# Spline tables copied by two engines, cells as bytes, router loaded early, and a reworked second attention

### What does this kernel compute?

```python
h = tokens(x)                                     # patches @ W, positions, class rows
h = h + attention8(layernorm(h))                  # 8 heads, causal
# experts: the best 2 of 8 for each token
logits = ln(h) @ router_w.T + router_b
topk_val, topk_idx = top_k(logits, 2)
h = h + sum_k softmax(topk_val)[k] * expert[topk_idx[k]](ln(h))
# second attention: one head of width 128
q, k, v = split(ln(h) @ w_qkv, 3)
h = h + softmax(q @ k.T * 128**-0.5) @ v
# spline layer: each token goes to one of 64 tiles, by signs
xf = layernorm(ln(h)) * gamma + beta
tidx = nearest tile of sign(xf) to sign(Wd.mean(axis=1)), by cluster
hn = sigmoid(Wd[tidx] @ xf)
idx = clip(int(hn * 16), 0, 15)                   # cell, 0 to 15
hs = base[tidx, :, idx] + slope[tidx, :, idx] * (hn * 16 - idx)
h = h + ln(h) + (Wu[tidx] @ hs) * scale[tidx]
```

### Which lines change?

Spline loop: two of a turn's four table copies go to GpSimd, as 32-bit words; ScalarE makes the other two, at the start of its turn rather than at the end. Cells are stored, spread and tested as bytes, no longer as bf16. Routing: the router's weights are loaded in the first stage; three tiles are transposed into one bank, copied at once and scored a trio later; the product of the list step goes from GpSimd to VectorE. The sums over the down weights, which give the tiles' signs, move with their 4 MB load from the second attention to the expert loop. Second attention: GpSimd only takes the power; VectorE adds epsilon and refines the root. The class rows' output is computed turned and transposed once at the end, in place of two transfers.

```diff
 # spline loop
-        at = ring("at", [P, N], BF16)
-        src = ring("cells", [P, QS, N], BF16)
+        at = ring("at", [P, N], U8)
+        src = ring("cells", [P, QS, N], U8)
...
+            def take_tables(p):          # gpsimd
+                z = p % RING
+                ts = tiles_of(mybir.EngineType.Pool, p)
+                pool.wait_ge(s_look, p * 2 + 2)
+                for b in range(PAIR):
+                    pool.tensor_copy(table[b][z][:].rearrange("p q n c -> p (q n c)").bitcast(U32),
+                                     tables[:, ts[b]].rearrange("p q n c u -> p (q n c u)").bitcast(U32))\
+                        .then_inc(s_tab, 1)
...
                 if p + AHEAD + 3 < QUADS:
                     gather(p + AHEAD + 3)
+                if p + 2 < QUADS:
+                    take_tables(p + 2)
...
             def take_tables(p, z):       # scalar
                 ts = tiles_of(mybir.EngineType.Activation, p)
                 act.wait_ge(s_look, p * 2 + 2)
-                for b in range(QUAD):
+                for b in range(PAIR, QUAD):
                     nc.scalar.copy(table[b][z][:]...)
...
             def step(p, z, turn, known):
                 back = known is None or p > 0
+                if there(p, 2, known):
+                    take_tables(p + 2, z(2))
                 if back:
                     turned(p - 1, z(-1))
...
                 if there(p, AHEAD, known):
                     store_cells(p + AHEAD, z(AHEAD))
-                if there(p, 2, known):
-                    take_tables(p + 2, z(2))
 # routing
-                sp.dma_start(router[:], a["router"]).then_inc(s_router, 16)
...
-                    pool.tensor_tensor(holds[n % 2][:, :, 1, :], at_column[n % 2][:],
+                    dve.tensor_tensor(holds[n % 2][:, :, 1, :], at_column[n % 2][:],
...
 # experts, for each block from the ninth on
+                def sum_wd(b):
+                    n = b - EBLOCKS // 5
+                    if n >= 0:
+                        now = slice(n * EACH, (n + 1) * EACH)
+                        dve.wait_ge(s_wd, 16)
+                        dve.tensor_reduce(wd_sum[:, now], wd[:, now, :], AX_X, ALU.add).then_inc(s_sums, 1)
 # second attention
-                rsqrt_steps(pool, ch, mv[:, :, 1], minus_half[:], veps[:], newton[:], rstd[:]).then_inc(s_rstd, 1)
+                pool.tensor_tensor(newton[:], veps[:], minus_half[:], ALU.pow).then_inc(s_root, 1)
...
+            def refine(u):
+                dve.wait_ge(s_root, u + 1)
+                ch.step(dve.tensor_tensor(rstd[:], newton[:], newton[:], ALU.mult))
+                ch.step(dve.tensor_tensor(rstd[:], rstd[:], veps[:], ALU.mult))
+                ch.step(dve.tensor_scalar(rstd[:], rstd[:], -0.5, 1.5, ALU.mult, ALU.add))
+                ch.step(dve.tensor_tensor(rstd[:], rstd[:], newton[:], ALU.mult))
...
-                now = slice(g * EACH, (g + 1) * EACH)
-                ch.mark(dve.tensor_reduce(wd_sum[:, now], wd[:, now, :], AX_X, ALU.add))
...
-                    mm = nc.tensor.matmul(ps_c[0:CLS, i * D:(i + 1) * D], probsT[0:SEQ, i, 0:CLS], values,
+                    mm = nc.tensor.matmul(ps_c[:, i * CLS:(i + 1) * CLS], values, probsT[0:SEQ, i, 0:CLS],
...
-            for c in range(CLS):
-                sp.dma_start(o_cls_rows[c::CLS, :], o_cls[c:c + 1, :, :]).then_inc(s_rows, 16)
...
+            nc.tensor.transpose(ps_c[:, 0:P], oT_cls[:].rearrange("p i c -> p (i c)"), ident[:]).then_inc(s_rows, 1)
```

More of the change, by code:

```diff
@@ L33 @@
 U32 = mybir.dt.uint32
+U8 = mybir.dt.uint8
 AX_X = mybir.AxisListType.X
@@ L98, in tile_statistics, with patch_attention @@
         ch.mark(ch.eng.bn_stats(stats[:, t, :], x[:, t, :]))
-def patch_attention(nc, resid, ident, a, tables, unit_mask, s_turns, token_stats):
+def patch_attention(nc, resid, ident, a, routing, tables, unit_mask, s_turns, token_stats):
     with ExitStack() as ctx:
@@ L307, in _ @@
             norm_scale(2)
-            pool.wait_ge(s_w2, 16)
+            pool.wait_ge(s_w2, 48)
             pool.wait_ge(s_xn, 1)
@@ L433, in _ @@
                 act.dma_start(dst, src).then_inc(s_w, 16)
-            act.dma_start(b_out[:], row_bc(a["bo"])).then_inc(s_w2, 16)
+            for dst, src in [(b_out[:], row_bc(a["bo"])), (routing[0][:], a["router"]),
+                             (routing[1][:], row_bc(a["router_b"]))]:
+                act.dma_start(dst, src).then_inc(s_w2, 16)
             def norm_transposed(g):
@@ L672, in norm_statistics, with experts @@
                                     op0=ALU.mult, op1=ALU.add)
-def experts(nc, resid, ident, a, s_turns, stats, routed, picks):
+def experts(nc, resid, ident, a, routing, s_turns, stats, wd_sum, routed, picks):
     xn_rows, picked_y = routed
@@ L699, in sem @@
                 return prep.enter_context(nc.semaphore(name))
-            ps_x = [prep.enter_context(nc.psum_tensor(f"ex_ps_x{j}", [P, 512], F32)) for j in range(TRIO)]
+            ps_x = [prep.enter_context(nc.psum_tensor(f"ex_ps_x{b}", [P, 512], F32)) for b in range(2)]
             ps_l = prep.enter_context(nc.psum_tensor("ex_ps_logits", [P, 512], F32))
@@ L705, in experts @@
             ps_list = prep.enter_context(nc.psum_tensor("ex_ps_list", [P, 512], F32))
-            router = sb("ex_router", [P, EXPERTS])
-            rb = sb("ex_router_bias", [P, EXPERTS])
+            router, rb = routing
             mean, var, veps, root, rstd, t0, t1 = (
@@ L711, in experts @@
             xn = sb("ex_xn", [P, TILES, D])
-            xTs = [sb(f"ex_xTs{j}", [P, P]) for j in range(TRIO)]
+            xTs = [sb(f"ex_xTs{b}", [P, TRIO * P]) for b in range(2)]
             logits, second, eq, pick1, pick2 = (
@@ L737, in experts @@
             PIECES = [(k, t) for k in range(PICKS) for t in range(0, TILES, CUT)]
-            s_router = sem("ex_router_loaded")
             s_dve = sem("ex_dve_chain")
@@ L758, in experts @@
             s_part = sem("ex_parts_held")
-            s_tile = sem("ex_tiles_held")
             s_list = sem("ex_list_in_psum")
@@ L764, in _ @@
             def _(sp):
-                sp.dma_start(router[:], a["router"]).then_inc(s_router, 16)
-                sp.dma_start(rb[:], row_bc(a["router_b"])).then_inc(s_router, 16)
                 sp.dma_start(w_all[:], a["expert_w"]).then_inc(s_w, 16)
@@ L798, in _ @@
                 pool.wait_ge(s_const, 11)
[L799 to L802, removed]
-                    pool.tensor_tensor(holds[n % 2][:, :, 1, :], at_column[n % 2][:],
-                                       tile_no[:, k, t:t + CUT, None].to_broadcast([P, CUT, SLOTS]),
-                                       ALU.mult).then_inc(s_tile, 1)
             @block.vector
@@ L817, in _ @@
                                           ALU.subtract, ALU.mult).then_inc(s_xn, 1)
-                dve.wait_ge(s_logit, TILES + TRIO)
+                dve.wait_ge(s_logit, TRIOS)
                 dve.wait_ge(s_const, 11)
-                dve.wait_ge(s_router, 32)
                 def wide(x):
@@ L877, in _ @@
                         dve.wait_ge(s_part, n - 1)
-                        dve.wait_ge(s_tile, n - 1)
+                        dve.wait_ge(s_list, n - 1)
                     dve.tensor_tensor(at_column[n % 2][:], column_no[:, None, :].to_broadcast([P, CUT, SLOTS]),
@@ L881, in _ @@
                                       ALU.is_equal).then_inc(s_column, 1)
[L882 to L886, removed]
+                    ch.mark(dve.tensor_tensor(at_line[n % 2][:], line_no[:, None, :].to_broadcast([P, CUT, P]),
+                                              low[:, k, t:t + CUT, None].to_broadcast([P, CUT, P]), ALU.is_equal))
+                    dve.wait_ge(s_column, n + 1)
+                    ch.sync()
+                    dve.tensor_tensor(holds[n % 2][:, :, 1, :], at_column[n % 2][:],
+                                      tile_no[:, k, t:t + CUT, None].to_broadcast([P, CUT, SLOTS]),
+                                      ALU.mult).then_inc(s_line, 1)
                 dve.wait_ge(s_list, len(PIECES))
@@ L901, in _ @@
                 nc.scalar.activation(root[:], veps[:], ACT.Sqrt).then_inc(s_root, 1)
[L902 to L908, removed]
+                for i in range(TRIOS):
+                    act.wait_ge(s_xT_ps, i + 1)
+                    if i >= 2:
+                        act.wait_ge(s_logit, i - 1)
+                    nc.scalar.copy(xTs[i % 2][:], ps_x[i % 2][:, 0:TRIO * P]).then_inc(s_xT, 1)
                 act.wait_ge(s_dl, 1)
@@ L920, in _, with turn, score @@
             def _(pe):
[L921 to L924, removed]
+                def turn(i):
+                    pe.wait_ge(s_xn, (i + 1) * TRIO)
+                    if i >= 2:
+                        pe.wait_ge(s_xT, i - 1)
+                    for j in range(TRIO):
+                        mm = nc.tensor.transpose(ps_x[i % 2][:, j * P:(j + 1) * P], xn[:, i * TRIO + j, :], ident[:])
+                    mm.then_inc(s_xT_ps, 1)
+                def score(i):
```

(110 more changed lines are left out.)

### What does the profiler show before the change?

The page is one execution under the profiler, slowest core; times in us unless marked ns, Lnnn a source line. Parts: engine busy times, 40 slices in busy tenths (PEclk is TensorE's granted clock), DMA queues, the critical chain, the costliest instruction groups (busy, mean ns, idle before and its releaser), DMA issues. The chain is left out here.

```text
span 1160.8 us, 26275 instructions
## 1 busy us (share of the span) xinstructions
PE 829.2 (71%) x8340; PEld 657.8 (57%) x8340; DVE 685.9 (59%) x1611; ACT 466.3 (40%) x1008; POOL 608.1 (52%) x893
## 2 busy tenths in 40 slices
PE   5999999999965825999539888053377777677750
PEld 5777777777754614999525555031255555555540
DVE  1565665665654494666347776776276566666652
ACT  0333333333333312444213333531356666666651
POOL 2677777777674046777377771404224444444321
PEclk9999999999975556999867888565555555555555
DMA  7432333333200501334621110021588888888875
GB/s 266 167 104 104 124 124 106 104 121 124 83 1 2 202 1 41 92 94 93 166 81 35 32 34 1 2 75 27 137 202 205 198 210 207 207 211 213 186 160 159
DMA packets 94032, 136.46 MB, mean 118 GB/s; under 512 B 12560, under 2 KB 80704, under 8 KB 85152
## 3 DMA queue, kind: packets, MB, share of 16 engines
q1 hardware_dynamic: 69840, 78.13, 21.8%
q10 hardware_dynamic: 15248, 39.52, 14.6%
q0 software_dynamic: 8896, 18.24, 6.5%
HBM read 117.56 MB, written 18.22 MB: 117 GB/s over the span
## 5 line engine op out<-in xcount | busy, mean ns | idle before, releaser
L500 PE MATMUL pa_tokens<-pa_w_patch,pa_x 128*128 128x128 f32 x1216 | 173.9, 288 | 12.5 <-DMA pa_x<-in_x_tail 12.5
L500 PEld LDWEIGHTS pa_tokens<-pa_w_patch,pa_x 128*128 128x128 f32 x1216 | 150.5, 195 | 26.5 <-issue 22.5
L2047 POOL DMA_INDIRECT y_rows<-bl_y,sp_to_row x66 | 65.9, 998 | 173.5 <-ACTq L2170 163.4
L2143 ACT COPY bl_table<-tables 128x768 bf16 x132 | 99.9, 828 | 48.6 <-PE bl_ps_looked_up L2264 34.1
L282 POOL TENSOR_TENSOR tables<-pa_tables_parts,unit_mask 128x256 bf16 (+1 forms) x192 | 115.1, 629 | 4.4 <-POOL pa_tables_parts L277 4.4
L1004 POOL DMA_INDIRECT ex_xring<-xn_rows,ex_from_row x80 | 84.9, 1061 | 28.6 <-issue 23.8
L265 POOL TENSOR_TENSOR pa_probs<-pa_probs,pa_rsum 66x528 f32<-66x528 f32 x64 | 68.8, 1075 | 54.1 <-DVE pa_rsum L386 54.0
L2254 PE MATMUL bl_ps_y<-bl_wu,bl_hsT 128*64 128x128 f32 x264 | 37.0, 434 | 78.6 <-ACT bl_hsT L2157 78.6
L2093 DVE TENSOR_REDUCE bl_looked<-bl_ps_looked_up 128x128 f32<-128x384 f32 x132 | 72.8, 555 | 28.3 <-PE bl_ps_looked_up L2264 27.4
L1223 POOL DMA_INDIRECT at_got<-picked_y,dest_row x66 | 69.4, 1051 | 35.3 <-issue 18.3
L2087 DVE TENSOR_SCALAR bl_hot<-bl_cells,bl_grid 128x2048 bf16<-128x2048 bf16 x66 | 46.8, 751 | 58.4 <-DMA bl_cells<-cells 58.4
(11 more groups left out here) (359 smaller groups left out, 1921.7 us busy)
## 6 DMA issues: line engine op xcount, KB each, us to landing
pa_x<-in_x SPq DMA_DIRECT2D x32, 1152.0 KB, 5.0
bl_cells<-cells ACTq DMA_DIRECT2D x33, 1024.0 KB, 7.5
bl_wu<-in_spline_wu SPq DMA_DIRECT2D x132, 65.0 KB
bl_wd<-in_spline_wd SPq DMA_DIRECT2D x132, 64.0 KB
picked_y<-ex_yring SPq DMA_DIRECT2D x40, 128.0 KB, 2.2
at_wd<-in_wd_sums SPq DMA_DIRECT2D x1, 4096.0 KB, 14.0
ex_w_all<-in_expert_w SPq DMA_DIRECT2D x1, 3600.0 KB, 13.6
xn_rows<-ex_xn SPq DMA_DIRECT2D x3, 704.0 KB, 7.4
```

The lines of the kernel that those rows point to most:

```text
L500: mm = nc.tensor.matmul(ps_tok[:, t * D:(t + 1) * D], x_patch[t][:, c, :], w_patch[:, c, :], start=(c == 0), stop=(c == PC - 1))
L2047: pool.indirect_dma_start(out=y_rows, out_offset=bass.IndirectOffsetOnAxis(ap=to_row[:, c:c + 1], axis=0), in_=y[z][:, pair, :], in_offset ...
L2143: nc.scalar.copy(table[b][z][:].rearrange("p q n c -> p (q n c)"), tables[:, ts[b]].rearrange("p q n c u -> p (q n c u)")).then_inc(s_tab, 1)
```

### How long did it take before?

| | |
|---|---|
| median time, 3 runs | 1162.39 us |
| the profiled execution's own time | 1163.52 us |
| its span | 1160.8 us |
| TensorE (PE) busy | 829.2 us, 71% |
| VectorE (DVE) busy | 685.9 us, 59% |
| GpSimd (POOL) busy | 608.1 us, 52% |
| ScalarE (ACT) busy | 466.3 us, 40% |
| spline loop and end, 830 to 1161 us | 331 us: PE 209.3, DVE 189.3, ACT 191.0, POOL 118.7 busy; DMA share 0.82, granted clock 0.50 |

### Faster or slower?

New time over old: 0.9527, so faster.

The changed kernel took 1106.45 us (median of 4 runs, 1102.63 to 1112.35) beside 1161.8 us for the kernel before: a ratio of 0.9527, 95% interval 0.948 to 0.9574, 55 us less. A stage is bounded by the instructions that its row names.

What follows compares the result with a forecast made beforehand. The prediction took ScalarE's serial chain to set the pace of the spline loop, where the change weighs most. Its terms, 33, 8, 3 and 6 us, summed to 50 us off 1162.4: 1112 us, range 1078 to 1144.

Steps and rivals of the forecast that it cites:

- the 33 forecast: Spline loop: a turn of about 8.3 us rather than 9.4, counted as 33 x 1.0 = 33 us off.
- ScalarE's serial chain sets the pace: Spline loop: no engine is full; table copies recur 9.46 us apart, and TensorE waits 2.42 us for the copy behind them.
- Putting them ahead of the turned copy: Spline loop: with halving the table copies, takes about 1.5 us from ScalarE and most of TensorE's wait.
- booked as a cost only: Spline loop: two one-hot tests on bytes would take about 2.4 us instead of 1.42, 1 us more.
- The slower end that it named: Spline loop: a 10.5 us turn, 36 us more, less 17 elsewhere, 1181 us; chance of slower 0.07.
- Take 8 us back: Second attention's start: VectorE waits 13.7 us for first gathered rows beside the 4 MB load that moves; 8 us off.
- Nothing gained: Second attention's loop: 0.68 us of sums leaves, about 0.9 us of refinement comes; only some waits for GpSimd's root gained.
- 3 us for the class rows: End of the second attention: the class rows' two transfers, 3 us off.
- 6 us for the routing: Early router, batched turns and a list step without GpSimd: 6 us off.

### Why was the prediction right in its total and not in all its steps?

The main cause: the spline loop fell from 287.8 to 247.5 us because GpSimd makes two of ScalarE's four table copies while the cells go as bytes, and most of the gain needed both. With the split and cells as bf16 the loop took 270.9 us, with bytes and four copies on ScalarE 288.5 us. With the other parts of the change kept, giving the copies back to the end of ScalarE's turn cost 44 us (1150.35 against 1106.45 us) and giving the bytes back 31 us (1137.51 us). Two limits lay one under the other: ScalarE's chain first, the transfers next.

- The total was forecast as 1112 us, in a range of 1078 to 1144; 1106.45 us came. Its closeness is partly luck. In the profiled runs 50.2 us came off, against 50 in the sum, but the loop gave 40.3 us for the 33 forecast, the stretch ahead of its first one-hot test gave 4.0 us that no term held, while the experts and the start of the second attention together gave 2.8 us for 8 and the first stage took 3.6 us more.
- "ScalarE's serial chain sets the pace" was right as far as it went. With all four copies on ScalarE, TensorE waited 86 us in the loop for the turned copy behind them, with bytes as with bf16 (78.2 us before).
- "Putting them ahead of the turned copy" was wrong. The copies already stood there: the end of a loop's turn is followed by the head of the next. With ScalarE's two copies put back at the end of its turn the kernel took 1107.21 us against 1106.45. With four copies on ScalarE the head was even the slower place, 1156.91 us against 1150.35.
- The bytes were booked as a cost only. The cost was sized well (about 2.4 us forecast for two tests, 2.5 us measured; one test went from 751 to 1280 ns). The gain was missing: after the split, the broadcast of 1 MB a turn would have been the limit, with a DMA share of 0.92 and 40.4 us of VectorE's waits for cells. The prediction read 0.91 us of wait for cells in a turn as a delay behind ScalarE, and did not ask what the transfers would do in a shorter turn. The turn was forecast at about 8.3 us; 7.73 us was measured. The turn before was taken as 9.4 us, from one interval of the trace, where the mean of 32 was 8.99; and 9.4 less 8.3 is 1.1 us a turn, not the 1.0 that went into the sum. So the turn itself was missed by 0.6 us, but the saving, which the sum uses, by only 0.26 (1.26 against 1.0).
- The page "VectorE: DVE Perf Modes" of the Trainium skill, in its section "The perf-mode tier table", has 693 ns for a tensor_scalar on 2048 bf16 elements and 1227 ns on f32; here the test took 751 ns on bf16 and 1280 ns on bytes, so each was within 10% of one of the two figures, and the bytes ran about as fast as the page has f32.
- The slower end that it named, a turn of 10.5 us because GpSimd's copies and VectorE's tests hold each other up and bytes run slower still, did not come: the turn took 7.73 us, though the two engines did hold each other up (numbers below).
- "Take 8 us back" at the start of the second attention: 9.7 us came off there, but 6.9 us went on in the expert stage, where the moved 4 MB load held the first gather's rows back (first transpose 10.9 us after the first gather, 4.2 us before). Net 2.8 us. No run separates the load from the other edits of that start. The price of the load at its new place was left out of the sum. With the load issued one block later the kernel was no faster, 1110.1 us: the wait came a few blocks later.
- "Nothing gained" in the attention's groups came true (112.1 to 112.7 us), but its reason, a VectorE "nearly full" in a turn of 6.10 us, does not hold: VectorE was busy 72% of that loop, whose 15 intervals between softmaxes took 7.5 us each on average. TensorE, busy 89%, waited 7.3 us less afterwards and computed 8.0 us longer, at a granted clock of 0.75 instead of 0.84; why the loop stayed as long is open. About right were 3 us for the class rows (3.1) and 6 us for the routing (4.9), whose parts no run separates.

### What carries over to other kernels?

When two limits lie close together, removing one alone shows little of its worth: here bytes were worth nothing without the split and 31 us with it, and the split alone took 17 us off the loop where both took 40. Before counting a saved resource as irrelevant, ask what it would be loaded with in the turn that the rest of the change makes possible. And in a pipelined loop, moving work from the end of the body to its head leaves it between the same neighbours and only changes the turn that it is done for: it gained nothing with two copies and lost 6.6 us with four. A large load moved out of one stage loses much of what it gains if the next stage's own transfers wait behind it: the experts' DMA share was only 0.38, yet the 4 MB held up the gathers that feed a TensorE without slack, and 6.9 of 9.7 us went back.

### What did the runs show of the hardware?

GpSimd and VectorE hold each other up here. GpSimd's issue of an indirect store took 0.97 us alone and 2.12 us beside the one-hot tests on bytes (median 1549 ns in the changed loop, 985 ns before). VectorE's product of two SBUF tiles took a median of 718 ns in the changed loop, where GpSimd's copies fall beside it (0.73 us in the timeline above), and 418 ns with no copies on GpSimd. In the routing, VectorE's column test took 2.52 us while GpSimd made a product, and 1.07 us once that product was VectorE's own. The page "SBUF — State Buffer" of the Trainium skill, section "Who interferes with whom", states that VectorE in a two-port mode and GpSimd block each other, by which came first, GpSimd's writing of descriptors included, and that a VectorE operation with two SBUF inputs contends with a GpSimd operation that reads SBUF. These numbers agree; which mode the test on bytes ran in, no trace records.

A copy of one table took GpSimd a median of 526 ns as 384 32-bit words, and ScalarE 830 ns as 768 bf16 elements. The two differ in form as well as in engine, so this does not say which of these makes the difference.
